# Softmax context in two groups of pairs, with six additions inside the first attention

## The edit

The three blocks become one. `attention_softmax` becomes the class `SoftmaxAttention`, whose parts are called at the head of `experts`' own engine programs; its steps are the same, but four more of them stand unrolled (the loop ends four steps sooner). `softmax_context` becomes `SoftmaxContext`, which works on two pairs at a time. For pairs 0 and 1 it runs behind steps 20 to 26 of the attention; for pairs 2 and 3 its first parts run behind steps 29 and 30, and the rest after the attention, between the applications. The scaling and the folds of `kx` go from VectorE to GpSimd, and K's and Q's small operations are done together. Applications 0 to 5 go behind steps 28 to 31 of the attention, in the banks PS0 and PS1. The tables are prepared behind steps 0 to 3. The core of the diff, with the context's moved formulas cut:

```diff
-def steps(eng, ahead, step, between=None, behind=None, start=None):
+def steps(eng, ahead, step, between=None, behind=None, start=None, tail=0):
...
-    last = (NCH - ahead) // SIDES
+    last = (NCH - ahead) // SIDES - tail
...
+class SoftmaxAttention:
...
+    def steps(self, eng, step, behind=None):
+        steps(eng, 6, step, behind=behind, tail=1)
...
+    def run_tensor(self, pe, apply):
...
+        def behind(s_):
+            if s_ == 3:
+                ctx.fold_tables(pe)
+            elif s_ == 25:
+                ctx.turn(pe, FIRST_TWO)
+            elif s_ == 26:
+                ctx.product(pe, FIRST_TWO)
+            for i in apply_early(s_, 1):
+                if i == 0:
+                    pe.wait_ge(s.cent, NCH)
+                apply.product(pe, i)
+        self.steps(pe, step, behind)
+    def run_scalar(self, act):
...
+        def behind(s_):
+            if s_ == 3:
+                ctx.tables_out(act)
+            elif s_ == 21:
+                ctx.factors(act, FIRST_TWO)
+            elif s_ == 25:
+                ctx.turned_back(act, FIRST_TWO)
+            elif s_ == 30:
+                ctx.factors(act, LAST_TWO)
+        self.steps(act, step, behind)
+    def run_gpsimd(self, pool, apply):
...
+        ctx.zeros(pool)
+        prep = ctx.table_pieces(pool)
...
+        def behind(s_):
+            if s_ == 0:
+                pool.wait_ge(self.out.mw_in, 16)
+            if 0 <= s_ < SIDES:
+                for _ in range(4):
+                    next(prep)
+            elif s_ == 22:
+                ctx.scale(pool, FIRST_TWO)
+            elif s_ == 23:
+                ctx.fold(pool, FIRST_TWO, (4,))
+            elif s_ == 24:
+                ctx.fold(pool, FIRST_TWO, (2, 1))
+            for i in apply_early(s_, 2):
+                if i == 0:
+                    ctx.wait_done(pool, FIRST_TWO)
+                apply.weights(pool, i)
+        self.steps(pool, step, behind)
+    def run_vector(self, dve, apply):
...
+        def behind(s_):
+            if s_ in (20, 29):
+                ctx.distances(dve, FIRST_TWO if s_ == 20 else LAST_TWO)
+            elif s_ in (22, 30):
+                ctx.totals(dve, FIRST_TWO if s_ == 22 else LAST_TWO)
+            elif s_ == 26:
+                ctx.weights(dve, FIRST_TWO)
+            for i in apply_early(s_):
+                apply.add(dve, i)
+                if i > 0:
+                    apply.stats(dve, i - 1)
+        self.steps(dve, step, behind)
...
+APPLY_EARLY = {28: (0, 1), 29: (1, 2), 30: (2, 4), 31: (4, 6)}
+EARLY = 6
+def apply_early(s, ahead=0):
+    if s not in APPLY_EARLY:
+        return range(0)
+    lo, hi = APPLY_EARLY[s]
+    return range(lo + ahead if lo else 0, hi + ahead)
+class SoftmaxContext:
...
+    def distances(self, dve, pairs):
+        m, v = self.m, self.nc.vector
+        lo, hi = PER * pairs[0], PER * pairs[1]
+        for nmax, made, bias, at in ((self.r.nmk, self.a0.mk, "bk0", 0), (self.r.nmq, self.a0.mq, "bq0", NCH)):
+            dve.wait_ge(made, hi)
+            self.link(dve, v.tensor_scalar(self.d[:, at + lo:at + hi], nmax[:, lo:hi], m.w(bias), None, ALU.subtract))
+        d = self.chunks_of(self.d, pairs)
+        self.link(dve, v.tensor_reduce(self.pairs_of(self.nM, pairs), d, AX.X, ALU.min))
+        self.link(dve, v.tensor_tensor(d, self.each(self.nM, pairs), d, ALU.subtract))
+
+    def factors(self, act, pairs):
+        act.wait_ge(self.s.d, self.LINKS * self.group(pairs) + 4)
+        self.nc.scalar.activation(self.chunks_of(self.r.f, pairs), self.chunks_of(self.d, pairs), ACT.Exp).then_inc(self.s.f, 1)
+
+    def totals(self, dve, pairs):
+        v = self.nc.vector
+        f, sums, tot = self.chunks_of(self.r.f, pairs), self.chunks_of(self.r.sums, pairs), self.pairs_of(self.tot, pairs)
+        dve.wait_ge(self.s.f, self.group(pairs) + 1)
+        dve.wait_ge(self.a0.eq, PER * pairs[1])
+        self.link(dve, v.tensor_tensor(sums, sums, f, ALU.mult))
+        self.link(dve, v.tensor_reduce(tot, sums, AX.X, ALU.add))
+        self.link(dve, v.reciprocal(tot, tot))
+        self.link(dve, v.tensor_tensor(f, f, self.each(self.tot, pairs), ALU.mult))
+
+    def scale(self, pool, pairs):
+        pool.wait_ge(self.s.d, self.LINKS * self.group(pairs) + 8)
+        pool.wait_ge(self.a0.kxs, PER * pairs[1])
+        kx = per_token(self.kx)[:, PER * pairs[0]:PER * pairs[1], :]
+        self.link_pool(pool, self.nc.gpsimd.tensor_tensor(kx, kx, spread(self.r.f[:, PER * pairs[0]:PER * pairs[1]], C), ALU.mult))
+
+    def fold(self, pool, pairs, halves):
+        v = self.kx.rearrange("p (a j c) -> p a j c", j=PER, c=C)[:, pairs[0]:pairs[1], :, :]
+        for n in halves:
+            self.link_pool(pool, self.nc.gpsimd.tensor_tensor(v[:, :, 0:n, :], v[:, :, 0:n, :], v[:, :, n:2 * n, :], ALU.add))
+
+    def turn(self, pe, pairs):
+        pe.wait_ge(self.s.p, 4 * (self.group(pairs) + 1))
+        for a in range(*pairs):
+            at = (a - pairs[0]) * P
+            mm = self.nc.tensor.transpose(self.tpP[self.group(pairs)][0:C, at:at + P], self.kx[:, a * PER * C:a * PER * C + C], self.m.w("I"))
+        mm.then_inc(self.s.tp, 1)
+
+    def turned_back(self, act, pairs):
+        act.wait_ge(self.s.tp, self.group(pairs) + 1)
+        self.nc.scalar.copy(self.kxnT[0:C, pairs[0] * P:pairs[1] * P], self.tpP[self.group(pairs)][0:C, :]).then_inc(self.s.t, 1)
+
+    def product(self, pe, pairs):
+        pe.wait_ge(self.s.t, self.group(pairs) + 1)
+        for a in range(*pairs):
+            at = (a - pairs[0]) * C
+            mm = self.nc.tensor.matmul(self.kvP[self.group(pairs)][:, at:at + C], self.kxnT[0:C, a * P:(a + 1) * P], self.m.w("WV0T")[0:C, :],
+                                       start=True, stop=True)
+        mm.then_inc(self.s.kv, 1)
+
+    def weights(self, dve, pairs):
+        dve.wait_ge(self.s.kv, self.group(pairs) + 1)
+        dve.wait_ge(self.s.zero, 1)
+        for h in range(2):
+            q = slice(h * C, (h + 1) * C)
+            self.link(dve, self.nc.vector.tensor_tensor(
+                self.kv[q, :].rearrange("p (a f) -> p a f", f=P)[:, pairs[0]:pairs[1], h * C:(h + 1) * C],
+                self.kvP[self.group(pairs)][q, :].rearrange("p (a c) -> p a c", c=C),
+                self.m.w("BV0")[q, :].unsqueeze(1).to_broadcast([C, 2, C]), ALU.add))
+
+    def wait_done(self, eng, pairs):
+        eng.wait_ge(self.s.d, self.LINKS * (self.group(pairs) + 1))
+
+    def zeros(self, pool):
+        self.nc.gpsimd.memset(self.kv, 0.0).then_inc(self.s.zero, 1)
+
...
-def softmax_context(nc, m, r):
...
-            link(dve, nc.vector.tensor_tensor(per_token(r.kx), per_token(r.kx), spread(fk, C), ALU.mult))
...
-            for n in HALVES:
-                link(dve, nc.vector.tensor_tensor(v[:, :, 0:n, :], v[:, :, 0:n, :], v[:, :, n:2 * n, :], ALU.add))
...
 class Apply:
...
+    def bank(self, i):
+        return self.m.PS[(i % 2) if i < APPLY_FIRST + 2 else 2 + 2 * (i % 2)][:, :]
...
-            for i in range(APPLY_FIRST + 4):
+            attend_first.run_gpsimd(pool, apply)
+            for i in range(EARLY + 2, APPLY_FIRST + 4):
+                if i == EARLY + 2:
+                    context.scale(pool, LAST_TWO)
+                elif EARLY + 3 <= i <= EARLY + 5:
+                    context.fold(pool, LAST_TWO, (4 >> (i - EARLY - 3),))
                 apply.weights(pool, i)
+            context.wait_done(pool, LAST_TWO)
 
...
+            attend_first.run_scalar(act)
+            context.turned_back(act, LAST_TWO)
             first.root(act)
...
-            for i in range(APPLY_FIRST + 2):
-                if i == PER + 1:
+            attend_first.run_tensor(pe, apply)
+            for i in range(EARLY + 1, APPLY_FIRST + 2):
+                if i == PER + 2:
                     first.mean_mm(pe)
-                elif i == PER + 2:
+                    context.turn(pe, LAST_TWO)
+                elif i == PER + 3:
                     first.variance_mm(pe)
                 apply.product(pe, i)
+            context.product(pe, LAST_TWO)
+            for done, n in ((tb.folded, 2), (tb.prep, 16), (a0.xs, NCH), (a0.eq, NCH)):
+                pe.wait_ge(done, n)
 
...
-            for i in range(PER + 1):
+            attend_first.run_vector(dve, apply)
+            for i in range(EARLY, PER + 1):
                 apply.add(dve, i)
-                if i > 0:
-                    apply.stats(dve, i - 1)
+                apply.stats(dve, i - 1)
             first.aggregate(dve, apply)
             first.variance(dve)
             apply.stats(dve, PER)
             apply.add(dve, PER + 1)
             apply.stats(dve, PER + 1)
             first.factors(dve)
+            context.weights(dve, LAST_TWO)
...
-        attention_softmax(nc, m, x, r, wpk)
-        softmax_context(nc, m, r)
-        experts(nc, m, r, x)
+        experts(nc, m, r, x, wpk)
```

(298 more changed lines are left out.)

10 lines of the change are left out of this document (5 added, 5 removed).

## What the kernel has to compute

```python
def _L0_conv_ref(x, Wq, bq, Wk, bk, Wv, bv, gn_weight, gn_bias):
    B, C, H, W = x.shape                          # 8, 64, 64, 64
    xs = x.reshape(B, C, H * W).transpose(0, 2, 1)
    Q = xs @ Wq.T + bq
    K = xs @ Wk.T + bk
    V = xs @ Wv.T + bv
    Q = jax.nn.softmax(Q, axis=1)                 # over the 4096 tokens
    K = jax.nn.softmax(K, axis=1)
    KV = jnp.einsum('bsc,bsd->bcd', K, V)
    Z = jnp.einsum('bsc,bcd->bsd', Q, KV)
    xs = xs + Z
    x_gn = _group_norm(xs.transpose(0, 2, 1), gn_weight, gn_bias)   # 8 groups, over channels and tokens
    return x_gn.transpose(0, 2, 1).reshape(B, C, H, W)
...
x = x + _L0_conv_ref(_ln_c(x), ...)
t = _to_tokens(x)
t = t + _L0_ffn_ref(_ln_t(t), ...)                # top 2 of 8 experts
x = _from_tokens(t, x)
x = x + _L1_conv_ref(_ln_c(x), ..., 8)            # linear attention with relu, 8 heads
t = _to_tokens(x)
t = t + _L1_ffn_ref(_ln_t(t), ...)                # recurrence over the tokens
```

## The kernel as it stood

| what | value |
|---|---|
| time, median of 3 runs | 782.24 us (782.17 to 782.62) |
| profiled execution's own time | 781.13 us |
| its span | 779.3 us |
| PE busy | 676.2 us (87%) |
| DVE busy | 647.7 us (83%) |
| ACT busy | 471.0 us (60%) |
| POOL busy | 450.2 us (58%) |
| mean granted TensorE clock | 0.957 |

### Its profile

The page is one execution under the profiler, slowest core; times in us unless marked ns, Lnnn a source line. Parts: engine busy times, 40 slices in busy tenths (PEclk is TensorE's granted clock), DMA queues, the critical chain, the costliest instruction groups (busy, mean ns, idle before and its releaser), DMA issues. The chain is left out here.

```text
span 779.3 us, 17480 instructions
## 1 busy us (share of the span) xinstructions
PE 676.2 (87%) x4218; PEld 391.9 (50%) x4246; DVE 647.7 (83%) x1908; ACT 471.0 (60%) x1040; POOL 450.2 (58%) x903
## 2 busy tenths in 40 slices
PE   5999999388599998999999889999987999958970
PEld 3666665224344444444434324777764555537860
DVE  4999997599878878878877877878868999968987
ACT  3666665027677877777777323666653565638970
POOL 3555552524567777777777765666633566640670
PEclk9999999599899999999999999999999999998995
DMA  5222120003445444444443411555535344410019
GB/s 190 74 68 67 67 68 1 28 0 103 126 123 136 134 112 132 110 132 122 123 135 101 115 54 41 151 176 162 167 78 176 149 176 166 184 55 1 1 67 366
DMA packets 45794, 86.42 MB, mean 111 GB/s; under 512 B 6448, under 2 KB 6576, under 8 KB 45616
## 3 DMA queue, kind: packets, MB, share of 16 engines
q1 hardware_dynamic: 45744, 85.85, 35.6%
HBM read 18.71 MB, written 16.78 MB: 46 GB/s over the span
## 5 line engine op out<-in xcount | busy, mean ns | idle before, releaser
L318 POOL TENSOR_TENSOR YA<-YA 128x512 f32<-128x512 f32 x96 | 100.2, 1043 | 110.1 <-DVE YA L305 77.2
L1497 DVE TENSOR_TENSOR YA<-PS,YA 128x512 f32<-128x512 f32 x192 | 125.2, 683 | 21.5 <-PE PS L1397 17.4
L272 DVE BATCH_NORM_STATS2 YA<-PS 128x6 f32<-128x64 f32 x768 | 109.4, 215 | 22.6 <-PE PS L264 12.5
L1417 PE MATMUL PS<-YA 128*64 128x512 f32 x512 | 123.8, 605 | 0.0
L1335 ACT ACTIVATE YA<-YA,small 64x256 f32 (+1 forms) x128 | 107.4, 839 | 4.6 <-DVE small L1140 1.3
L1272 POOL TENSOR_TENSOR YA<-YA 128x512 f32<-128x512 f32 x64 | 81.6, 1277 | 33.0 <-ACT YA L1325 33.0
L309 ACT ACTIVATE YA<-YA,W 128x8 f32<-128x8 f32 x96 | 28.5, 297 | 80.3 <-POOL YA L292 80.3
L264 PE MATMUL PS<-W,YA 128*128 128x128 f32 x384 | 61.6, 285 | 13.4 <-DMA YA<-x_dram 8.5
L1397 PE MATMUL PS<-YA 128*128 128x512 bf16 x171 | 62.0, 384 | 9.0 <-DVE YA L1497 3.6
L305 DVE TENSOR_TENSOR YA<-PS,YA 128x512 f32<-128x512 f32 x96 | 65.2, 679 | 5.0 <-POOL YA L286 2.4
L1325 ACT COPY YA<-PS 128x512 f32<-128x512 f32 x64 | 37.6, 588 | 50.8 <-PE PS L1417 47.6
(11 more groups left out here) (199 smaller groups left out, 1587.5 us busy)
## 6 DMA issues: line engine op xcount, KB each, us to landing
YA<-YA SPq DMA_DIRECT2D x192, 128.0 KB, 2.3
YA<-x_dram SPq DMA_DIRECT2D x64, 256.0 KB, 2.8
X<-YA SPq DMA_DIRECT2D x64, 256.0 KB, 2.3
YA<-X SPq DMA_DIRECT2D x32, 256.0 KB, 2.4
x_scratch<-YA SPq DMA_DIRECT2D x32, 256.0 KB, 2.3
out_dram<-X SPq DMA_DIRECT2D x16, 512.0 KB, 5.3
W<-wpk_dram SPq DMA_DIRECT2D x1, 1032.0 KB, 6.5
YA<-mpk_dram SPq DMA_DIRECT2D x1, 778.0 KB, 6.1
```

The lines of the kernel that those rows point to most:

```text
L272: ins = nc.vector.bn_stats(side.st[par][:, 6 * g:6 * (g + 1)], side.tok[par][:, g * C:(g + 1) * C])
L318: nc.gpsimd.tensor_tensor(views(side.xT[four]), views(side.xT[four]), groups(side.rstd[par]), ALU.mult).then_inc(s.norm, 1)
L1417: mm = nc.tensor.matmul(moP[h * C:(h + 1) * C, :], mw("WE")[:, e * C:(e + 1) * C], xg[2 * e + h], start=False, stop=(e == E // 2 - 1), ski ...
L1497: nc.vector.tensor_tensor(xg[q], gbD[q % 2][:, :], dup[four][q % 2], ALU.mult).then_inc(s.xgd, 1)
```

## Timing with the edit

Run time went down by 1.8%.

| | before | change |
|---|---|---|
| time, median | 782.2 us (780.63 to 782.62) | 767.84 us (767.16 to 768.45) |
| profiled execution's own time / span | 781.13 / 779.3 us | 767.73 / 765.9 us |
| PE / DVE / POOL busy | 676.2 / 647.7 / 450.2 us | 672.3 / 642.2 / 455.7 us |
| mean granted TensorE clock | 0.957 | 0.967 |

The ratio is 0.9819, 95% interval 0.9806 to 0.9832: 14.4 us saved, where 11.7 were forecast. The engines' busy times hardly move (at most 5.5 us); what shrank is mostly waiting.

What follows compares the result with a forecast made beforehand. TensorE and VectorE were taken as full in the attention, then a 34.10 us seam. Last copy 7.7 us later plus 12.7 behind it saves 13.7; less 2 given back, 11.7: 770.5 us, between 765 and 777.

Steps and rivals of the forecast that it cites:

- serial seam: From last context copy to next phase's first affine: 34.10 us, TensorE busy 19.31; removing the context was to save 13.7 us.
- First two pairs: Attention steps where VectorE is full: eight small operations, 2.5 us, and weights, 0.85 us, add 3.3 us.
- Last four steps: Attention's end: 7.3 us more VectorE work ahead of the last copy, mostly held by 3.57 us idle; with stalls, 4.4 us.
- Behind the last copy: Up to first affine: additions and statistics 6.8 us, stalls 0.7, chain from aggregate 4.6, transposes 0.6; 12.7 us.
- Given back: Last weights on VectorE, 1 us, and the tables' work in the first steps, 1 us, taken off the saving.
- GpSimd hides its work: Attention: GpSimd's scaling and folds should hide, as it is busy 48.36 of 90 us.
- The loss that was feared: Normalisation and last twelve steps stalled by GpSimd's scaling and waits, 1.2 us each: 14.4 us lost, 785 us; slower 0.03.

## Afterwards

### Why the prediction was right, and where its sum was not

**Main cause, shown.** The forecast was 770.5 us, faster, because the softmax context would leave the serial seam between the attention's last copy and the first normalisation. It did: the kernel went from 782.2 to 767.84 us. With the applications behind the attention in both, putting the whole context behind it as well took the time from 769.69 to 779.54 us on one chip: 9.85 us, the largest part of the gain. In that kernel the first two pairs' links fill 9.90 us between the last copy and the end of the weights, with TensorE, ScalarE and VectorE idle for 6 to 7 us at a time; inside the attention the same links run between the other chunks' work and lengthen the steps by 1.70 us (27.18 against 25.48 from the 21st to the 28th context copy, which is VectorE's copy of a chunk's product, one for each of the 32 chunks). With the whole context behind the attention the kernel is still 3.4 us faster than the one before (782.95 us on that chip); which of the other parts of the change bring that wasn't tried apart.

**First two pairs, 3.3 us forecast, 1.70 measured.** The work was priced too dear: the eight small operations take 0.18 to 0.29 us each, 1.62 in all, and the weights 0.60, where 2.5 and 0.85 were counted. (The 0.31 was the mean of two rows of 0.42 and 0.19.) A part of these 2.22 us was taken up in the steps: VectorE's two reductions of a chunk, which start 0.81 us apart in the kernel before (118.13 and 118.94), start 0.60 apart in the change behind the added operations (104.42 and 105.02).

**Last four steps, 4.4 us forecast, 5.71 and 7.01 measured (two profiled executions, copies 28 to 32: 17.23 and 18.53 against 11.52 us). This step of the prediction failed.** It set all the added work against VectorE's idle time (3.57 us) and left TensorE out, though the row it used has TensorE busy 8.37 of 9.80 us there. The last two pairs' small operations did fit: with all additions behind the attention these steps took 11.82 us, 0.30 more than before. The early additions didn't: they cost the other 5.41 us. Windows of these four steps (us, then busy time and count of PE, PEld, DVE, ACT and POOL, granted clock, DMA share, GB/s) in the kernel before, with the additions behind the attention, and in the change with the clock at 1.00:

```profile
124.03:135.55 11.52, 10.32 (x95) 5.90 (x93) 7.61 (x15) 6.25 (x18) 1.04 (x1) 1.00 0.01 1
127.19:139.01 11.82, 10.41 (x96) 6.05 (x95) 8.98 (x24) 5.89 (x16) 1.76 (x3) 1.00 0.01 1
128.31:145.54 17.23, 14.90 (x106) 7.72 (x105) 13.64 (x30) 5.88 (x16) 3.75 (x8) 1.00 0.00 1
```

With the early additions TensorE works 4.49 us more and VectorE 4.66, and VectorE's idle time doesn't shrink (2.84 us without them, 3.59 with). The early products need TensorE too, and in its program they stand ahead of the next chunk's own product: in the other profiled execution of the change it is busy without a gap from 128 to 136 us while VectorE works 5.23 of these 8 us, and the step with the first two early products takes 5.08 us where it took 3.36. Windows of that execution, columns as above:

```profile
128.00:132.00 4.00, 4.00 (x31) 2.62 (x31) 2.71 (x6) 2.54 (x6) 0.12 (x1) 1.00 0.00 0
132.00:136.00 4.00, 4.00 (x27) 2.00 (x26) 2.52 (x5) 1.06 (x4) 0.80 (x2) 1.00 0.00 0
136.00:139.00 3.00, 2.37 (x24) 1.32 (x23) 2.69 (x8) 1.78 (x5) 0.40 (x1) 1.00 0.00 0
139.00:142.00 3.00, 1.29 (x3) 0.49 (x4) 2.86 (x9) 0.00 (x0) 0.40 (x1) 0.96 0.00 0
142.00:145.00 3.00, 3.00 (x19) 1.38 (x19) 1.59 (x5) 0.00 (x0) 0.40 (x1) 0.50 0.00 0
```

First TensorE is full, then VectorE (2.69 and 2.86 of 3.00). So the additions found no free engine. In the last of these rows the granted clock is 0.50, and that step took 5.48 us against 4.19 in the execution without the fall, which makes the difference between 7.01 and 5.71. The additions lengthened the four steps by 5.41 to 6.71 us and shortened what follows the last copy by about as much, 4.87 to 5.14 us (10.46 to 10.73 us from its start to the first affine against 15.60). With all additions behind the attention the kernel took 768.30 us beside 767.63, intervals overlapping: that half of the change brought nothing that can be measured. Moving one addition a step later brought the last copy 1.39 us earlier and the affine 0.35: there the work of the additions counts, 1.36 us for one addition and its statistic, and their order little.

**Behind the last copy, 12.7 us forecast, 10.50 measured (10.73 from the copy's start).** The five additions and statistics took 6.47 us, from 144.86 to 151.33, where 6.8 and 0.7 us of stalls were counted; one wait of 0.32 us is in them, and their rows overlap, so that an addition with its statistic starts 1.19 us behind the one before (146.06, 147.25, 148.44) and not the 1.37 that the two durations (0.676 and 0.692) add up to. The chain from aggregate to affine took 4.09 us with the transposes in it, where 4.6 and 0.6 were counted. The old 4.6 came from a stretch with a granted clock of 0.63, in which VectorE waited 0.39 us for an application's product; in the change the clock there was 1.00.

**Given back, 2 us forecast, 2.25 measured.** The tables' work cost 0.80 us (19.56 against 18.76 from the first to the sixth copy). From the first affine to the experts' first residual addition the change takes 55.18 us (155.45 to 210.63) against 53.73 before (169.88 to 223.61): 1.45 us. VectorE's next addition starts 1.25 us behind the first affine (156.70), where it started 0.07 behind it (169.95): it first waits for the last pairs' product and makes their weights.

**GpSimd hides its work: borne out by the trace, too small for the times.** With the first two pairs' scaling and folds on VectorE the steps from the 21st to the 27th copy took 26.20 us against 23.49 to 23.51, which is VectorE's 2.70 us for them; the time was 769.21 us, a difference within the intervals. The loss that was feared, a further 1.2 us in each of twelve steps by stalls, didn't come: from the 21st to the last copy the steps grew by 8.71 and 7.40 us, where 7.7 were counted.

**The sum, and luck.** Counted from the start of the last copy, the old seam is 34.33 us; 22.4 were to be spent. The change's two profiled executions spend 21.7 (1.70 + 7.01 + 10.73 + 0.80 + 1.45) and 20.0 (1.69 + 5.71 + 10.46 + 0.77 + 1.41), so that 12.6 and 14.3 us are left, where 11.7 were forecast; the medians have 14.4. Too little was counted for the last steps (1.3 to 2.6 us) and too much for the first pairs (1.6) and behind the copy (2.0 to 2.2). These errors partly cancelled, so that the forecast came as near as it did is in part luck.

### What to carry to other kernels

Between two phases that each fill their engines, look for a chain in which the engines wait for each other: split it into groups that are ready at different times and start the first group inside the phase before; here that was worth 9.85 us, with the steps that took the links in longer by 1.70 and 0.30 us already counted. Work that keeps an engine busy on either side of the boundary need not gain by moving: here six additions lengthened the phase before by as much as they shortened the seam, since TensorE and then VectorE were full where they went. Before moving such work, look at every engine that it needs in the window, not at the one with the largest gap.
